# Selective scan and quantized FFN on eight cores: ScalarE makes the diagonals of D and six diagonals of C

## The edit

Three edits. The diagonal of D of each tile is made by ScalarE at the same slot, with an activation that scales the identity by a column. The diagonals of C for states 8, 9, 11, 12, 13 and 15 are made by ScalarE as eight such activations each, in front of the scan; VectorE's list of diagonals is shorter by them. VectorE copies C once to a float32 tile, since the scale of an activation is read from there.

```diff
+        CTf = sb(esD, "CTf", NC8 * N)
...
         diag_order = [("P", z) for z in ZN]
+
+        act_diags = [k for k in range(N) if k not in ZN][-6:]
         for k in range(N):
-            diag_order += [("B", k)] if k in ZN else [("B", k), ("C", k)]
+            diag_order += [("B", k)] if k in ZN or k in act_diags else [("B", k), ("C", k)]
...
# TensorE, sum_states
-                    pe.wait_ge(v_dD, i + 1)
+                    pe.wait_ge(a_dD, i + 1)
...
-                    if i == 0:
+                    if i == 0 and n in act_diags:
+                        pe.wait_ge(a_dg, act_diags.index(n) + 1)
+                    elif i == 0:
                         pe.wait_ge(v_dg, diag_at[("C", n)] + 1)
...
# ScalarE
+            def diag_D(i):
+                if i >= 2:
+                    act.wait_ge(p_y, N * (i - 2) + 1)
+                act.activation(dD[i % 2][:], identb[:], AF.Copy, scale=dvec[:, i : i + 1]).then_inc(a_dD, 1)
+
+            def diag_C(n):
+                act.wait_ge(v_BT, 2)
+                for c in range(NC8):
+                    o = (n * NC8 + c) * 128
+                    ins = act.activation(diagC[:, o : o + 128], identb[:], AF.Copy, scale=CTf[:, c * N + n : c * N + n + 1])
+                ins.then_inc(a_dg, 1)
+
             prepare(0)
             for p in range(5):
                 decay_prefix(p)
             prepare(1)
             for p in range(5, PL):
                 decay_prefix(p)
+                if p % 3 == 2 and p // 3 - 2 in range(len(act_diags)):
+                    diag_C(act_diags[p // 3 - 2])
+            diag_C(act_diags[5])
+            diag_D(0)
             decay_own(0)
...
+                if n == 10 and i + 1 < NT:
+                    diag_D(i + 1)
...
# VectorE
-            def diag_D(i):
-                if i >= 2:
-                    v.wait_ge(p_y, N * (i - 2) + 1)
-                v.tensor_scalar_mul(dD[i % 2][:], identb[:], dvec[:, i : i + 1]).then_inc(v_dD, 1)
-
...
             v.wait_ge(v_BT, 1)
+            v.tensor_copy(CTf[:].rearrange("p (c n) -> p c n", n=N),
+                          bass.AP(BT, NC8 * 32 + N, [[2 * NC8 * 32, 128], [32, NC8], [1, N]])).then_inc(v_BT, 1)
...
-                diagonals(left.pop(0))
+                if left:
+                    diagonals(left.pop(0))
             for it in left:
                 diagonals(it)
-            diag_D(0)
             take_carry(0)
...
-                if n == 10 and i + 1 < NT:
-                    diag_D(i + 1)
```

More of the change, by code:

```diff
@@ L76, in _build @@
         v_xw, v_xc, v_A, v_bc, v_dtin = sem("v_xw"), sem("v_xc"), sem("v_A"), sem("v_bc"), sem("v_dtin")
-        v_BT, v_dg, v_dD = sem("v_BT"), sem("v_dg"), sem("v_dD")
+        v_BT, v_dg = sem("v_BT"), sem("v_dg")
+        a_dg, a_dD = sem("a_dg"), sem("a_dD")
         v_R, v_c, v_P, v_O, v_w = sem("v_R"), sem("v_c"), sem("v_P"), sem("v_O"), sem("v_w")
```

## The computation

```python
xp = einsum('bld,rd->blr', x, x_proj_w)            # 128 columns dt_in, 16 columns B, 16 columns C
dt = softplus(einsum('blr,dr->bld', dt_in, dt_proj_w) + dt_proj_b)
dA = exp(dt[..., None] * A)                        # A = -exp(A_log)
dBx = dt[..., None] * B[:, :, None, :] * x[..., None]
def step(h, inp):
    dA_t, dBx_t, C_t = inp
    h = dA_t * h + dBx_t
    y = einsum('bdn,bn->bd', h, C_t)
    return (h, y)
y = scan(step) + D * x
x = layernorm(x + y)
x = layernorm(x + ffn(x, weight))                  # ffn: int8 quantized 4096 x 4096 product
```

## Where the time went without the edit

| quantity | value |
|---|---|
| median of 3 runs | 2378.94 us (2376.73 to 2423.2) |
| profiled execution, time | 2380.43 us |
| profiled execution, span of its slowest core | 2378.9 us |
| VectorE busy | 1921.8 us, 81% |
| ScalarE busy | 1605.0 us, 67% |
| GpSimd busy | 1437.0 us, 60% |
| TensorE busy, matmul | 1594.6 us, 67% |
| from 500 to 1000 us: VectorE, GpSimd, ScalarE, TensorE busy | 489.0, 443.9, 423.7, 324.5 us |
| granted TensorE clock, whole span | 0.78 |

### Profiler output for the unedited kernel

One profiled execution on the slowest core, in us unless ns is written; L12 is line 12 of the kernel. 1 busy time (PEld: TensorE's weight loads), 2 busy tenths in 40 slices (PEclk: granted clock), 3 DMA queues, 4 the chain that ended last, 5 costly groups with the idle time before them and its releaser, 6 DMA issues.

```text
span 2378.9 us, 48173 instructions; the slowest of 8 cores (2363.7 to 2378.9 us)
## 1 busy us (share of the span) xinstructions
PE 1594.6 (67%) x16304; PEld 1183.9 (50%) x16304; DVE 1921.8 (81%) x1439; ACT 1605.0 (67%) x1603; POOL 1437.0 (60%) x733
## 2 busy tenths in 40 slices
PE   4634656666666666666666766666345799999893
PEld 1213556555555566555565655656233455555441
DVE  1279999999999999999999999999777555655533
ACT  2356888888888888888888888885565444444411
POOL 0015889889988998998899899883123122222220
PEclk9955787777778767777777677787557899999996
DMA  9947999999999999999999999999754656666478
GB/s 314 336 108 132 180 173 182 167 175 174 178 176 185 175 179 176 175 178 179 178 183 174 176 175 177 180 171 214 243 199 176 227 192 216 223 225 215 156 259 311
DMA packets 963671, 464.49 MB, mean 195 GB/s; under 512 B 918116, under 2 KB 926436, under 8 KB 951144
## 3 DMA queue, kind: packets, MB, share of 16 engines
q1 hardware_dynamic: 957960, 381.72, 80.1%
q10 hardware_dynamic: 5472, 79.69, 9.4%
HBM read 204.37 MB, written 38.81 MB: 102 GB/s over the span
## 4 chain that ended last, share of the span: by engine, by line
PE 32%; DVE 29%; issue 16%; DMA 11%; ACT 6%; SPq 3%; POOL 2%; DVEq 1%; ACTq 0%; POOLq 0%
DVE hr L1125 21%; PE ps_F L700 13%; PE ps_I L588 8%; DMA xld<-xT 4%; PE ps_y L622 3%; PE ps_y L613 3%; PE ps_T L682 2%; DMA hT<-hr 2%; DMA out<-Wn 2%; DVE slab L1160 1%; DVE wamax L1180 1%; DMA ye<-yT_st 1%; DVE dD L1097 1%; ACT dAr L840 1%; PE ps_c L552 1%
## 5 line engine op out<-in xcount | busy, mean ns | idle before, releaser
L1125 DVE TENSOR_TENSOR_SCAN hr<-dAr,carry,ps_I 128x1024 bf16<-128x1024 bf16 x384 | 871.3, 2321 | 9.2 <-PE ps_I L588 9.1
L1357 POOL TENSOR_TENSOR wr<-Er,up 128x1024 bf16<-128x1024 bf16 x367 | 776.0, 2125 | 157.3 <-ACT Er L831 153.8
L840 ACT ACTIVATE dAr<-dto,A_sb 128x1024 bf16<-128x1024 f32 x512 | 585.8, 1145 | 195.8 <-DVE hr L1125 189.6
L588 PE MATMUL ps_I<-diagB,uT 128*128 128x128 bf16 x4096 | 417.8, 263 | 385.9 <-DVE hr L1125 380.5
L588 PEld LDWEIGHTS ps_I<-diagB,uT 128*128 128x128 bf16 x4096 | 335.8, 120 | 459.6 <-issue 456.7
L700 PE MATMUL ps_F<-slab,xqT 128*128 128x512 bf16 x2048 | 465.8, 387 | 0.0
L831 ACT ACTIVATE Er<-dtp,A_sb 128x1024 bf16<-128x1024 f32 x384 | 436.6, 1138 | 15.2 <-DVE wr L1081 9.1
L622 PE MATMUL ps_y<-hT,diagC 128*128 128x128 bf16 x3072 | 295.9, 257 | 47.4 <-DMA hT<-hr 46.7
L1368 POOL TENSOR_TENSOR gz<-hr,Crep 128x1024 bf16<-128x1024 bf16 x128 | 272.0, 2125 | 86.6 <-DVE hr L1125 81.7
L1125 DVE TENSOR_TENSOR_SCAN hr<-dAr,carryZ,ps_I 128x1024 bf16<-128x1024 bf16 x128 | 300.0, 2344 | 24.9 <-PE ps_I L588 19.4
L700 PEld LDWEIGHTS ps_F<-slab,xqT 128*128 128x128 bf16 x2048 | 201.6, 100 | 236.6 <-issue 17.7
(11 more groups left out here) (93 smaller groups left out, 1976.2 us busy)
## 6 DMA issues: line engine op xcount, KB each, us to landing
Wn<-W ACTq DMA_DIRECT2D x30, 2048.0 KB, 9.8
xld<-xT SPq DMA_DIRECT2D x32, 1024.0 KB, 10.8
xp<-xT SPq DMA_DIRECT2D x32, 512.0 KB, 5.3
xo<-xT SPq DMA_DIRECT2D x32, 512.0 KB, 5.0
dch<-x_own SPq DMA_DIRECT2D x64, 256.0 KB, 3.0
slab<-x_own SPq DMA_DIRECT2D x7, 2048.0 KB, 10.1
r_st<-dch SPq DMA_DIRECT2D x52, 256.0 KB, 3.9
out<-Wn ACTq DMA_DIRECT2D x6, 2048.0 KB, 10.5
```

What stands on the lines that cost most here:

```text
L588: mm = pe.matmul(ps[:, c * 128 : (c + 1) * 128], uT[i % 2][:, c * 128 : (c + 1) * 128], diagB[:, o : o + 128], start=True, stop=True)
L840: act.activation(dAr[g % 4][:], dto[i % 3][:], AF.Exp, scale=A_sb[:, g : g + 1]).then_inc(a_dA, 1)
L1125: nc.vector.tensor_tensor_scan(hr[g % 5][:], dAr[g % 4][:], ps_I[place[("O", g)] % 2][:], first, OP.mult, OP.add).then_inc(v_O, 1)
L1357: g_.tensor_tensor(wr[k % 4][:], Er[k % 3][:], up[i % 2][:], OP.mult).then_inc(g_w, 1)
```

## Expected

VectorE was taken to bound the kernel wherever the change acts. From 2378.9 us, 32 us in the loop and 7 us in front came off, giving 2340, plus 1 us for TensorE: 2341 us, range 2331 to 2357.

## Measured

Run time went down by 0.9%.

The changed kernel takes 2360.5 us (median of 5 runs, 2353.6 to 2402.4) against 2381.6 us before (5 runs). The ratio is 0.991, 95% interval 0.989 to 0.9929, about 21 us: faster, and within 2%. Medians here are of all runs, while ratios leave out disturbed ones, so ratios are the number to use.

A forecast was written before the change was run, and what follows sets the result against it.

The forecast's parts named there:

- In front of the scan: Before the scan, VectorE loses six diagonals of C, 6.8 us, and the first diagonal of D, 0.2 us.
- ScalarE's price: Before the scan, ScalarE's 128-column activations take 0.35 us, 0.25 back to back: 2 us a diagonal, 12 us in front.
- the forecast order: At the scan's start, ScalarE's first decay comes near 190 us, before VectorE is free at 192.
- the term 31 x 1.04 = 32 us: In the loop, VectorE no longer makes the diagonal of D, 1.04 us once a tile, saving 32 us.
- TensorE has the next input ready: In the loop, places where no such operation follows the scan show the next input ready; little returns as a wait.
- what comes back as a wait: In the loop, 1 us was added to the forecast time for what TensorE gives back.
- The rival of the prediction: First decays late, reverse sums stretching from 3.5 to 4.5 us: some 10 us gain, 2369 us; no chance of its own.

## Afterwards

### Why the prediction was right in direction and wrong in size

The prediction was 2341 us (2331 to 2357), 38 us less than the 2378.9 us that it started from; 2360.5 us were measured, a gain of 21 us. Faster and within 2% came out as forecast, at about half the size.

In what follows, a tile is 128 channels and a slot one of its 16 scans, numbered from 0.

**The main cause.** Taking the diagonal of D off VectorE frees about 34 us of it in the scan (31 of them, 36.2 us busy per core less 0.08 us of overlap each), but the kernel gets only about 20 us of that. The rest comes back as idle time of VectorE, nearly all of it waits for `ps_I`, the input of the scan that TensorE makes: 32.7 us before, 47.4 us after, as means over the cores. TensorE is late because, in its own order, it first waits for transposes made by DMA, and these are late behind a 512 KB load of x (`xo`) that SyncE issues in slot 9 of each tile. With that one load cut to a sixteenth the changed kernel's scan takes 1432.9 us instead of 1450.7. With both loads of x cut the change is worth 34.1 us in the scan (1465.2 to 1431.1) instead of 19.9 (1470.6 to 1450.7), and the idle time grows by 1.3 us instead of 14.7.

**In front of the scan: right.** Six diagonals of C and one of D fewer were to bring 7 us; the scan starts 6.8 us earlier (197.6 to 190.8, mean of the cores), and with the diagonals of C alone moved the kernel was 5.2 us faster. ScalarE's price was close as well: an activation of 128 columns takes 0.39 us, estimated at 0.35, and eight of them 2.43 us, estimated at 2, and they fitted into its idle time:

```profile
185.57 2.43 ACT L868 ACTIVATE diagC<-identb_sb,CTf 128x128 bf16<-128x128 bf16 x8
187.90 0.39 ACT L862 ACTIVATE dD<-identb_sb,dvec_sb 128x128 bf16<-128x128 bf16 x1
188.19 3.21 ACT L846 ACTIVATE dAr<-dto,A_sb 128x1024 bf16<-128x1024 f32 x3
193.02 0.69 ACT L794 ACTIVATE ebuf<-ps_dt,dtb_sb 128x512 f32<-128x512 f32 x1 [1.61 <-PE ps_dt L542]
```

This is ScalarE's timeline on the core with the 2348.0 us span: its first decay starts at 188.19 and that core's first scan at 191.70, so the forecast order held, with some 2 us to spare. The idle time in front of the 512-column activation is 1.61 us, where it was 12.75.

**In the loop: the term 31 x 1.04 = 32 us was right as work removed and wrong as time gained.** The prediction read from the slots with no such operation in them that "TensorE has the next input ready", and put only 1 us for what comes back as a wait; about 14 us came back. That reading is the step that failed. For the slot right behind the diagonal it held: VectorE waits at slot 11 no more after the change than before, on no core. But the time of a tile is also the time that the DMA queue of SyncE has for a tile's transfers, 26 transposes, two loads and a store, and it fell from 46.3 to 45.5 us (mean over tiles 1 to 28 of four cores). The place where that hurts is the `xo` load in slot 9, with the diagonal that stood in slot 10 right behind it: the transpose of the state of slot 11 lands 7.2 us behind its scan before and 8.3 us after, and with the load cut 6.8 us. That is as much later as the diagonal was long, which suggests that the pause at that place mattered; whether it did, or only the shorter tile, was not told apart by a run. The delay shows at slots 0 and 1 of the next tile. Added over all tiles, VectorE's idle time there was 4.1 us before and is 17.0 after, as means over the cores (1.7 to 6.5 and 12.1 to 22.1), which is 12.9 of the 14.7 us; with the `xo` load cut it is 2.0. At slot 6 it stayed at 9 us throughout.

**What the profile before had to say.** The prediction never looked at the DMA queue. Its packets filled 103.6% of the time of the 16 engines in the middle of the scan, the page's DMA row showed 9 in nearly every slice of the scan, and TensorE already waited 26.5 us in 840 for transposed states. These waits cost almost nothing then: the kernel before gained only 5.4 us in the scan when both loads were cut. The share by itself is no proof of harm, though: with the `xo` load alone cut it was still 102.4%, and VectorE's added waits were gone. The Trainium skill, Perfetto Trace Analysis, section "What 'DMA-bound' means", lists as separate limits, among others, the DMA engines and the issuing engine's sequencer when its track is solid with DMA slices. This case shows a nearly solid track: issuing took SyncE 85% of the scan before and 86% after (mean of the cores), and on core 2 it waited for the results of GpSimd and VectorE for 77 us of the scan before and 47 after. The cuts kept every issue and took only bytes, and VectorE's added waits went, so the number of issues is not what made the difference. The two limits are not separate here, though: the bytes of the `xo` load lengthen the issue of the transpose behind it, 2.7 us with the load whole and 1.4 with it cut.

**ScalarE as the culprit: no.** With the diagonal of D made only for the first two tiles, so that no engine makes it in the rest of the loop, the scan took 1448.9 us against 1450.7.

**The rest of the gap.** The mean span of the cores fell by 26.7 us (2371.6 to 2345.0), the slowest core's by 23.5 and the time by 21. The scan now differs by 9.6 us between cores, where it differed by 5.6 before and by 3.4 with both loads cut, and what comes behind the scan differs by 13 and 15 us between cores. A slowest core that lies further above the mean is what such waits would give, but no run isolates this last 5 us; it stays open.

**The rival of the prediction**, decays that come late and longer reverse sums with 2369 us, did not occur: the reverse sums in the scan took 105.1 us per core instead of 107.7.

**Left open:** whether the `xo` load delays the transposes by taking the DMA engines of its own core or through the memory that the cores share. A rival to the queue can be set aside: with the load cut, x also lands sooner for GpSimd, but GpSimd never waited for `xo` in the scan of core 2 even with it whole. Moving the load to another slot was not tried.

### What to carry to other kernels

When an operation is taken off the engine that sets the pace, ask which other queue used its time to catch up, and not only whether the next input is ready in the slot behind it. A DMA queue with a share near 100% and waits for it that cost nothing yet are a warning, not a verdict: price the gain of a faster pacemaker by what that queue can follow, and look at the slots after its largest transfer. Read the waits of the engine that sets the pace, by slot, and not only the total of an engine that feeds it: TensorE's total grew alike with the loads whole and cut. An experiment that cuts the bytes of one transfer and keeps its issue and its semaphore shows within one profile which transfer it is.

### What the runs showed of the hardware

A 128 x 128 `tensor_scalar` in bfloat16 on VectorE took 0.23 to 0.25 us where GpSimd was idle (the first and the last of the 32 diagonals of D before the change) and mostly 1.12 to 1.13 us, at most 1.50, while GpSimd ran its products, each 2.1 us long. The trace says what the difference is: on every core each of the 30 that ran beside a product ended 0.05 to 0.06 us behind the end of that product. So such an operation waits until the running product ends, and moving it is worth more than its own length says. The two long kinds of operations on VectorE beside it kept their length: the scan out of PSUM took 2.33 us beside an idle GpSimd and 2.32 beside a busy one, and the product with PSUM 1.21 and 1.20. On ScalarE the same small tile took 0.39 us with no such spread (0.384 to 0.389 over the 80 of core 6).

Issuing one DMA transpose of 128 x 1024 took SyncE 1.22 us at least, 1.25 in the median and up to 5.0 us in the trace before. The long ones stand behind other transfers: the first behind the `xo` load took 2.7 us on average, and 1.4 with that load cut. A plain load of 512 KB took 0.51 to 0.52 us to issue in the median.
